# Spills of W_out from ScalarE's queue, two maxima moved behind the scans, and W_out blocks 6 and 7 in halves

### What is the reference?

```python
h = x @ W_in.T + b_in
decay = exp(-softplus(log_A))
s = s * decay + B_p * h[t]              # over the sequence
y[t] = C_p * s
out = y @ W_out.T + b_out
x = LN(x + LN(out) * gamma + beta)
scale = max(abs(W)) / 127               # over the whole of W_fc, then of W_proj
Wq = clip(round(W / scale), -128, 127) * scale
g = gelu(x @ Wq_fc.T + b_fc + 2 * (x @ A_fc.T) @ B_fc.T)
f = g @ Wq_proj.T + b_proj + 2 * (g @ A_proj.T) @ B_proj.T
y = LN(x + f)
```

### What does the change do?

The maxima of quad 5, which stood behind scans 36 and 38, now stand behind the norm of block 0, and those of quad 4, which stood there, behind the norm of block 1. The spills of W_out blocks 8 to 15 are no longer issued by SyncE, in its order, but by ScalarE as soon as both halves of a block are out of PSUM. The products of blocks 6 and 7 are made in two halves each with two folds between them, and the second half of block 7 now follows fold 7.

```diff
--- before.py
+++ after.py
@@ -256,7 +256,7 @@
             return rre[AGAIN[i][0]][:]
 
 
-        HALVES = [13, 16, 19, 21, 24, 26, 31, 33, 36, 38]
+        HALVES = [13, 16, 19, 21, 24, 26, 31, 33]
 
         XS = [0, 1, 0, 1, 4, 5, 0, 1] + [2, 3] * 4
         xs_no = lambda b: XS[b]
@@ -300,11 +300,6 @@
                 def spill(b):
                     q.wait_ge(l_add, b + 1)
                     q.dma_start(out=aspill[b], in_=xsl(b)[:]).then_inc(d_sp[xs_no(b)], 16)
-
-                def spill_o(b):
-                    j = EORD.index(b)
-                    q.wait_ge(e_free, 2 * j + 2)
-                    q.dma_start(out=ospill[b], in_=esl(j)[:]).then_inc(d_os[j % 2], 16)
 
                 def load_o(b):
                     j = EORD.index(b)
@@ -379,30 +374,22 @@
                 q.wait_ge(f_full, WG)
                 load_q(6)
                 load_q(7)
-                spill_o(8)
 
                 q.wait_ge(s_carry, WG)
                 q.wait_ge(s_yc, 32)
                 q.dma_start(out=araw[:], in_=afc4).then_inc(d_la, 16)
-                spill_o(9)
                 spill(0)
                 load_x(2)
-                spill_o(10)
-                spill_o(11)
                 spill(1)
                 load_x(3)
                 load_x(4)
                 load_x(5)
-                spill_o(12)
-                spill_o(13)
                 spill(2)
                 load_x(6)
-                spill_o(14)
                 q.wait_ge(s_la, 2)
                 q.dma_start(out=araw[:], in_=apj4).then_inc(d_la, 16)
                 spill(3)
                 spill(4)
-                spill_o(15)
                 load_x(7)
                 spill(5)
                 load_p(0)
@@ -684,7 +671,7 @@
                                           start=(k == 0), stop=(k == NCH - 1))
                         mm.then_inc(f_full, 1)
 
-                def w_out(b):
+                def w_out(b, halves=(0, 1)):
 
                     if b % 4 == 0:
                         t.wait_ge(s_yc, 8 * (b // 4) + 8)
@@ -697,7 +684,7 @@
                         t.wait_ge(l_add, b - 1)
                     if b == EORD[0]:
                         t.wait_ge(f_free, WG)
-                    for h in range(2):
+                    for h in halves:
                         if b in EORD[1:]:
 
                             t.wait_ge(e_free, 2 * EORD.index(b) + h - 1)
@@ -831,13 +818,17 @@
                 w_out(15)
                 fold_fc(0)
                 fold_fc(1)
-                w_out(6)
+                w_out(6, (0,))
                 fold_fc(2)
                 fold_fc(3)
+                w_out(6, (1,))
                 trans(3)
-                w_out(7)
-                for n in range(4, 8):
-                    fold_fc(n)
+                fold_fc(4)
+                fold_fc(5)
+                w_out(7, (0,))
+                fold_fc(6)
+                fold_fc(7)
+                w_out(7, (1,))
                 trans(4)
                 trans(5)
 
@@ -924,6 +915,9 @@
                             s.wait_ge(d_os[j % 2], 16 * (j // 2))
                         s.activation(esl(j)[:, 512 * h:512 * h + 512], pE[:, 512 * h:512 * h + 512],
                                      AF.Identity).then_inc(e_free, 1)
+                    if b >= NHALF:
+                        s.wait_ge(e_free, 2 * j + 2)
+                        s.dma_start(out=ospill[b], in_=esl(j)[:]).then_inc(d_os[j % 2], 16)
 
                 def z_place(b):
 
@@ -1234,12 +1228,12 @@
                     scan(n)
                     if n in HALVES:
                         i = HALVES.index(n)
-                        amax_q([0, 1, 2, 3, 5][i // 2], i % 2)
+                        amax_q(i // 2, i % 2)
                 ln(0)
-                amax_q(4, 0)
-                amax_q(4, 1)
+                amax_q(5, 0)
+                amax_q(5, 1)
                 ln(1)
-                for q in (6, 7):
+                for q in (4, 6, 7):
                     amax_q(q, 0)
                     amax_q(q, 1)
                 amax_all(0)
```

### What did one profiled run look like?

The page is one execution under the profiler, slowest core; times in us unless marked ns, Lnnn a source line. Parts: engine busy times, 40 slices in busy tenths (PEclk is TensorE's granted clock), DMA queues, the critical chain, the costliest instruction groups (busy, mean ns, idle before and its releaser), DMA issues.

```text
span 673.3 us, 8814 instructions; the slowest of 8 cores (668.7 to 673.3 us)
## 1 busy us (share of the span) xinstructions
PE 619.3 (92%) x2857; PEld 280.5 (42%) x2914; DVE 342.2 (51%) x365; ACT 283.9 (42%) x353; POOL 184.2 (27%) x225
## 2 busy tenths in 40 slices
PE   1899896889887998999999999999999999999995
PEld 0344342434333443444444444444444444444442
DVE  0649976986699997787663212243412222000232
ACT  1356652457798848932066610026650004441000
POOL 5314332444221000223342373234410233000130
PEclk9989997989899999999999999999999999999998
DMA  8999999766666889776634301224200211000111
GB/s 112 173 254 298 223 270 336 273 228 199 210 249 196 335 253 279 256 168 210 210 127 134 117 32 62 94 94 157 94 32 32 89 68 63 1 0 1 63 62 63
DMA packets 20498, 102.99 MB, mean 153 GB/s; under 512 B 2659, under 2 KB 2787, under 8 KB 17510
## 3 DMA queue, kind: packets, MB, share of 16 engines
q1 hardware_dynamic: 18582, 91.94, 40.2%
q0 software_dynamic: 1872, 10.49, 9.6%
HBM read 91.93 MB, written 20.97 MB: 168 GB/s over the span
## 4 chain that ended last, share of the span: by engine, by line
PE 74%; DVE 8%; issue 6%; DMA 4%; ACT 3%; POOL 2%; another core or an unknown queue 1%; DVEq 0%; POOLq 0%; ACTq 0%
PE pO L793 31%; PE pF L772 29%; PE pF L683 4%; DMA xr<-xTt 4%; PE pF L750 2%; PE pF L707 2%; DVE samax L1088 2%; PE pF L793 2%; DVE srb L1081 2%; ACT ub L910 2%; DVE wfc L1140 1%; PE pO L707 1%; PE pO L741 1%; PE pF L721 1%
## 5 line engine op out<-in xcount | busy, mean ns | idle before, releaser
L772 PE MATMUL pF<-ybuf,wfc 128*128 128x512 bf16 x1002 | 226.1, 380 | 1.2
L793 PE MATMUL pO<-wpj,G 128*128 128x512 bf16 x942 | 217.4, 379 | 2.1 <-DVE lnr L1205 1.2
L975 ACT ACTIVATE G<-pF,sv,sscal 128x512 bf16<-128x512 f32 x128 | 99.2, 775 | 200.4 <-PE pF L772 197.3
L772 PEld LDWEIGHTS pF<-ybuf,wfc 128*128 128x128 bf16 x1024 | 100.2, 98 | 120.3 <-issue 1.7
L793 PEld LDWEIGHTS pO<-wpj,G 128*128 128x128 bf16 x960 | 93.8, 98 | 113.8 <-issue 1.6
L1205 DVE SCALAR_TENSOR_TENSOR lnr<-pO,sscal,lnr 128x1024 f32<-128x1024 f32 x13 | 16.7, 1283 | 180.1 <-PE pO L793 171.0
L683 PE MATMUL pF<-xr,win 128*128 128x512 bf16 x314 | 74.4, 396 | 20.1 <-DMA xr<-xTt 16.8
L683 PEld LDWEIGHTS pF<-xr,win 128*128 128x128 bf16 x320 | 31.6, 101 | 62.3 <-issue 29.4
L599 POOL TENSOR_SCALAR lnr<-lnr,rs,nb 128x1024 f32<-128x1024 f32 x14 | 16.7, 1192 | 103.5 <-DMA lnr<-aspill 64.7
L1081 DVE TENSOR_TENSOR_SCAN srb<-decay,carry,ub 128x512 f32<-128x512 f32 x32 | 40.0, 1275 | 7.8 <-ACT ub L910 4.9
L910 ACT ACTIVATE ub<-pF,cbb,cb 128x512 bf16<-128x512 f32 x40 | 30.8, 769 | 30.7 <-PE pF L683 30.7
(11 more groups left out here) (104 smaller groups left out, 522.5 us busy)
## 6 DMA issues: line engine op xcount, KB each, us to landing
rawp<-wpjP SPq DMA_DIRECT2D x9, 2048.0 KB, 10.9
rawq<-wfcQ SPq DMA_DIRECT2D x8, 2048.0 KB, 30.5
rre<-wpjP SPq DMA_DIRECT2D x16, 512.0 KB, 17.2
lnr<-xtok SPq DMA_DIRECT2D x14, 512.0 KB, 4.6
aspill<-lnr SPq DMA_DIRECT2D x14, 512.0 KB, 3.6
lnr<-aspill SPq DMA_DIRECT2D x14, 512.0 KB, 3.3
yout<-lnr SPq DMA_DIRECT2D x13, 512.0 KB, 2.6
xr<-xTt POOLq DMA_DIRECT2D x5, 1024.0 KB, 18.8
```

The source lines that it names most:

```text
L772: mm = t.matmul(fb(n), qdst(q)[:, k, 128 * m:128 * m + 128], ybuf[tt][:, k, :], start=(k == 0), stop=(k == NCH - 1))
L793: return t.matmul(pR(b)[:, 512 * h:512 * h + 512], G[:, gslot(m), 128 * (b % 4):128 * (b % 4) + 128], pdst(m)[:, 512 * h:512 * h + 512], s ...
L975: s.activation(G[:, p, :], fb(n), AF.Gelu, bias=col(C_BFC, m), scale=sscal[:, 1:2]).then_inc(f_free, 1)
```

### How fast was the old version?

| | us |
|---|---|
| Median of 3 timed runs | 675.43 (674.23 to 677.51) |
| The profiled execution, its own time | 674.83 |
| Its span on the slowest core (core 0) | 673.3 (all cores 668.7 to 673.3) |
| TensorE busy with matmuls | 619.3 (92%) |
| VectorE busy | 342.2 (51%) |
| ScalarE busy | 283.9 (42%) |
| GpSimd busy | 184.2 (27%) |
| Mean granted TensorE clock, core 0 | 0.984 |

### What happened to the run time?

The edit cost 1.4% of the run time.

The changed kernel is slower: 683.96 and 687.37 us, against 674.2 to 677.5 us for the kernel before; ratio 1.0145, 95% interval 1.0103 to 1.0188. Two of the four executions of the changed kernel and one of the four of the kernel before (699 to 762 us) were in a slower state that some executions of any kernel show, and all times here are of the others. The profiled execution took 683.96 us.

The account below looks back on a forecast made before the run. The prediction took VectorE to set the pace, with block 2's load as the stronger brake. It summed 2 to 4 us at TensorE and 1 us left from the halves to about 4 us less: 671.5 us, range 666.3 to 675.5.

Parts of the forecast that it names:

- The idle time of 10.15 us: VectorE's standstill mid-scans, waiting for quad 5's load; claimed filled by moved maxima, VectorE alone 8 to 9 us earlier, not all arriving.
- The last maxima end near 132: VectorE's last W_fc maxima, ending near 137.3 us before, claimed to end near 132 despite spills sharing bandwidth with loads.
- The next load is issued at 129 to 131 again: SyncE's load of token block 2, behind block 0's spill; claimed at 129 to 131 us, against 129.22 before.
- the term that I put at minus 2 to 4 us: TensorE before W_out block 4: shorter waiting and a moved or smaller slow restart, claimed to make 2 to 4 us.
- The wait of 2.42 us: TensorE's wait at 146.70 us, claimed to go, as TensorE would wait at the transpose of block 1 instead.
- the slow restart moves or shrinks: TensorE's eight multiplies taking 3.35 us; part of this claimed to move or shrink.
- The halves gain about 1 us, and the later load of W_proj cancels it: Folds: split removes a 1.11 us wait and a shorter one; block 7 ends 1.8 us later, delaying W_proj; 1 us left.
- Issuing the spills costs ScalarE little: ScalarE issuing eight spills: claimed to cost some tenths of a us each, mostly in its idle time.
- The rival of 677 us: W_proj's first tiles too late for VectorE, spills holding ScalarE in the transposes: 677 us; slower overall had chance 0.07.

### Why was the prediction wrong?

I forecast 671.5 us, about 4 us less, and gave 0.07 to slower. The changed kernel took 683.96 and 687.37 us, 1.45% more than the kernel before.

**The main cause.** Token block 2 comes too late, and through GpSimd's order it stops TensorE in front of the transpose of block 1. Its load waits until the spill of block 0 (the store that frees its buffer) has landed. With the maxima moved and the spills of the W_out blocks on ScalarE's queue, that load was issued at 133.8 us on the mean of the cores (129.4 before). GpSimd adds beta to block 2 before it makes the scale of block 1, so TensorE stood 8.3 us between the transposed maxima and the transpose of block 1 (0.2 before), and W_out block 4 started at 151.0 instead of 144.8. With one line of GpSimd moved, so that block 1's scale comes first, and no transfer changed, W_out block 4 started at 144.3, and the ratio fell from 1.0145 to 1.0039. Blocks 6 and 7 in halves, alone, measured 1.0040. That the whole remainder is theirs is argued from these equal numbers; no run had the late beta with whole blocks.

**"The idle time of 10.15 us is filled; VectorE alone could be 8 to 9 us earlier."** Right for the scans and the norm of block 0, which ended 12 us earlier on the mean, and of no use. The maxima moved alone measured 1.0011 (0.9991 to 1.0031). On core 1 the DMA engines were busy for 91% of the time or more in each part of the stretch from 94 to 126 us, before and after. VectorE's hole was the place where that limit showed first; closed there, it shows at the last two 2 MB loads of W_fc and at block 2.

**"The last maxima end near 132."** They ended at 134.7 on the mean and at 137.1 on the slowest core, because those two loads landed late: their delay was taken too small.

**"The next load is issued at 129 to 131 again, so the transpose of block 1 can hardly move, and TensorE waits there."** This names the mechanism that decided, and this is the step that failed, by its size. I took the load of block 2 to be as late as before because the same weight loads lie ahead of the spill of block 0. I let the spills on ScalarE's queue delay the weight loads, but not the spill of block 0 behind them. On their own queue they pass what waits in SyncE's, and on the slowest core the spill of block 0 took 28.06 us to land, 9.92 before. With the maxima moved and the spills left with SyncE, the load was issued at 130.4 us, inside my range; with both moved, at 134.4. With the spills of blocks 8 to 11 cut to a sixteenth, it was issued at 128.5, 5.3 us earlier than in the changed kernel, and the ratio was 1.0081. The transpose of block 1 came 4.5 us later than before, not at the same time, so the term that I put at minus 2 to 4 us for the start of W_out block 4 was plus 6.

**The parts were added as if they were independent.** ScalarE's spills alone measured 0.9997, the maxima alone 1.0011, both together 1.0088 (1.0073 to 1.0103). With the spills alone, they are issued late (the first at 111.7 us on core 1, against 104.3), because the scans hold everything back. With the maxima alone, the spills stay in SyncE's queue behind the weight loads, and TensorE is held by them instead, for 7 us on core 1, ahead of the maxima. Only together do early spills meet the weight loads.

**"The wait of 2.42 us goes, and the slow restart moves or shrinks."** Instead TensorE idled 3.91 and 9.16 us on the slowest core. Behind that, eight multiplies took 3.62 us instead of 1.89, and in the idle time the granted clock was 0.50: one slow restart, no smaller than the 3.35 us of before.

**"The halves gain about 1 us, and the later load of W_proj cancels it."** The folds were 1.2 us shorter and the load was issued 1.9 us later, both close. They don't cancel, because the kernel's time is that of its slowest core: with the halves alone, VectorE waited for the load on five of eight cores, 0.6 to 4.5 us. Halves alone measured 1.0040 (1.0019 to 1.0060). From the first feed-forward matmul to the end, the kernels with halves took 493.0 to 494.3 us on the mean of the cores, those with whole blocks 491.7 to 492.6. That this wait is all of the 0.4% is argued, not shown; no run had the halves without it.

**"Issuing the spills costs ScalarE little."** Right; the spills alone measured no difference.

**The rival of 677 us** (late W_proj, spills that hold ScalarE up) had the right sign, but its parts are the small ones: the late W_proj load comes with the halves, 0.4%, and in the changed kernel ScalarE's longest wait ahead of the transpose of block 1 was 11.80 us for GpSimd, against 5.30 and 3.91 for spills. The chance of 0.07 for slower was far too low for a forecast whose own text said that block 2's load, in saturated queues, decides.

**The experiments corrected me once more.** I first took the order within SyncE's queue as the fault. With the spill of block 0 issued by ScalarE it still took 21.0 us to land: the bytes are the limit, and a second queue only redistributes them. That run was nevertheless 0.6% faster than the changed kernel by the ratios (1.0080, 1.0057 to 1.0103), with block 2's load 2.9 us earlier.

### What carries over to other kernels?

When an engine idles on a load in a stretch with saturated transfers, moving its other work forward may gain nothing by itself (here 1.0011), and it can bring forward stores that compete with the loads (here 1.0088): list the transfers that become issuable earlier, and ask which small, urgent one stands behind them. Look for an engine that does work on late data before it finishes work on early data; here one such line turned a late load into a stop of TensorE of 8.3 us. Price the parts of a change together where they use the same DMA engines, and on the slowest core, not on the mean.

### What was not expected of the hardware?

- Two queues shared the DMA engines nearly packet for packet, so bytes were shared by packet size: 4.36 MB in 299 packets against 1.02 MB in 282, from 110 to 126 us on core 1 of the changed kernel. A 512 KB store beside 2 MB loads took 12.7 us there (median), and 4.8 us with the spills alone given to ScalarE, where most are issued behind the quads (median, core 1).
- In the 10 us from 94 to 104 us one to four of the eight cores moved 219 to 281 GB/s and the others 318 to 378, in every kernel of this study, and not the same cores each time; in the changed kernel core 1 moved 219 and core 3 373, and core 1 issued block 2's load 6.3 us later. In the profiled run of the kernel before one core was slow there and the spans differ by 4.6 us, in that of the changed kernel four were and they differ by 11.3. The main cause does not hang on these cores: on the others block 2's load was issued at 129.1 us on the mean before, at 131.5 in the changed kernel, at 133.4 with the maxima and the spills moved and the blocks whole, and at 133.7 with beta added later. What makes a core slow there stays open.
